# Layer 0's steps put in another order on four engines: gates, roundings and turns half a block sooner

## What was changed

The same steps are issued in another order on all four engines; no step is added or removed. One buffer grows: `sd`, the output factors of a pair, holds four pairs instead of two. In the four rounds TensorE does the third part of the hidden layer and the next block's turn ahead of the first pair's turn, and a pair's gate products ahead of the `down` before; VectorE rounds a block at the end of a round, ahead of the next pair's first product; GpSimd sends a pair ahead of the next block's root. At the start VectorE works out the slots ahead of block 1's statistics, and does `rows(1)` ahead of pair 1's second half; TensorE puts `second(2)` ahead of block 3's turn. The last six pairs are written out one by one.

```diff
# TensorE, the rounds
                 for i in range(1, TAIL):
-                    up(2 * i, 0)
-                    second(i + 2)
-                    up(2 * i, 1)
-                    if block_ok(i + 3):
-                        first(i + 3, 0)
-                    turn_inner(2 * i - 1)
-                    turn_rows(i + 1)
                     up(2 * i + 1, 0)
                     if block_ok(i + 3):
                         first(i + 3, 1)
                     down(2 * i - 1)
                     up(2 * i + 1, 1)
-                    turn_inner(2 * i)
                     if block_ok(i + 3):
                         first(i + 3, 2)
                     if block_ok(i + 4):
                         turn_x(i + 4)
+                    turn_inner(2 * i)
+                    up(2 * i + 2, 0)
                     down(2 * i)
+                    second(i + 3)
+                    if block_ok(i + 4):
+                        first(i + 4, 0)
+                    up(2 * i + 2, 1)
+                    turn_inner(2 * i + 1)
+                    turn_rows(i + 2)
...
# ScalarE, the rounds
                 for i in range(1, TAIL):
-                    gate(2 * i, 0)
-                    gate(2 * i, 1)
-                    quantise(2 * i - 1)
-                    if block_ok(i + 3):
-                        hidden(i + 3, 0)
                     inner_turned(2 * i - 1)
+                    rows_turned(i + 1)
                     gate(2 * i + 1, 0)
-                    rows_turned(i + 1)
+                    gate(2 * i + 1, 1)
                     if block_ok(i + 3):
                         hidden(i + 3, 1)
-                    gate(2 * i + 1, 1)
                     quantise(2 * i)
                     inner_turned(2 * i)
                     if block_ok(i + 3):
                         hidden(i + 3, 2)
                     if block_ok(i + 4):
                         turned(i + 4)
...
+                    gate(2 * i + 2, 0)
+                    quantise(2 * i + 1)
+                    gate(2 * i + 2, 1)
+                    if block_ok(i + 4):
+                        hidden(i + 4, 0)
...
# VectorE, the start and the rounds
                 residual(1)
+                begin.dve_slots(dve, ranks_of_types)
                 statistics(1)
                 inner(0, 0)
-                begin.dve_slots(dve, ranks_of_types)
                 inner(0, 1)
+                inner(1, 0)
                 scales(0)
-                inner(1, 0)
                 residual(2)
+                statistics(2)
+                rows(1)
                 inner(1, 1)
-                statistics(2)
                 scales(1)
-                rows(1)
                 outer(0)
+                inner(2, 0)
+                rows(2)
+                residual(3)
                 for i in range(1, TAIL):
-                    inner(2 * i, 0)
-                    rows(i + 1)
-                    residual(i + 2)
+                    statistics(i + 2)
                     inner(2 * i, 1)
-                    statistics(i + 2)
                     scales(2 * i)
                     inner(2 * i + 1, 0)
-                    outer(2 * i - 1)
                     inner(2 * i + 1, 1)
                     scales(2 * i + 1)
+                    outer(2 * i - 1)
+                    rows(i + 2)
                     outer(2 * i)
...
+                    inner(2 * i + 2, 0)
+                    residual(i + 3)
+                statistics(7)
+                inner(10, 1)
+                scales(10)
...
+                inner(15, 0)
+                inner(15, 1)
+                gate_hidden(0)
+                scales(15)
+                outer(13)
...
# GpSimd
                 for i in range(-1, LAST + 1):
+                    if pair_ok(2 * i - 2):
+                        scatter(2 * i - 2)
                     if block_ok(i + 2):
                         root(i + 2)
                         scale(i + 2)
-                    if pair_ok(2 * i - 2):
-                        scatter(2 * i - 2)
                     if pair_ok(2 * i - 1):
                         scatter(2 * i - 1)
```

More of the change, by code:

```diff
@@ L452, in layer_zero @@
         qs2 = sb("l_qs2", [P, 2, 2], stack=st)
[L453 removed]
+        sd = sb("l_sd", [P, 4, 2], stack=st)
         raw = sb("l_raw", [P, NSH * KF, D], stack=st)
@@ L638, in _ @@
                 turn_x(0)
-                for k in range(NK):
-                    first(0, k)
+                first(0, 0)
+                first(0, 1)
+                first(0, 2)
                 begin.pe_ranks(pe, totals_of_types, ranks_of_types)
@@ L684, in _ @@
                         turn_x(i + 4)
+                    turn_inner(2 * i)
+                    up(2 * i + 2, 0)
                     down(2 * i)
[L686 to L700, removed]
+                    second(i + 3)
[4 more added lines that the diff above has]
+                    turn_rows(i + 2)
+                up(11, 0)
+                up(11, 1)
+                down(9)
+                up(12, 0)
+                turn_inner(10)
+                up(12, 1)
+                up(13, 0)
+                down(10)
+                turn_inner(11)
+                turn_rows(7)
+                down(11)
+                up(13, 1)
+                up(14, 0)
+                up(14, 1)
+                turn_inner(12)
+                down(12)
+                gate_turn()
+                up(15, 0)
+                up(15, 1)
+                turn_inner(13)
+                gate_first(0)
+                down(13)
+                turn_inner(14)
+                gate_first(1)
                 gate_second(0)
-                turn_inner(NP2 - 1)
-                down(NP2 - 1)
+                down(14)
+                turn_inner(15)
+                down(15)
                 sums_of_biases()
@@ L961, in _ @@
                     scales(2 * i + 1)
+                    outer(2 * i - 1)
+                    rows(i + 2)
                     outer(2 * i)
-                for q in range(2 * TAIL, NP2):
-                    inner(q, 0)
-                    if q % 2 == 0 and q // 2 + 1 < NB:
-                        rows(q // 2 + 1)
-                    if q > 2 * TAIL:
-                        outer(q - 2)
-                    if q == 2 * TAIL:
-                        residual(NB - 1)
-                    inner(q, 1)
-                    if q == 2 * TAIL:
-                        statistics(NB - 1)
-                    scales(q)
-                    if q == NP2 - 3:
-                        gate_split()
-                    if q > NP2 - 3:
-                        gate_hidden(q - NP2 + 2)
@@ L979, in _ @@
-                outer(NP2 - 2)
+                    inner(2 * i + 2, 0)
[3 more added lines that the diff above has]
+                scales(10)
+                inner(11, 0)
+                outer(9)
+                inner(11, 1)
+                scales(11)
+                inner(12, 0)
+                inner(12, 1)
+                rows(7)
+                outer(10)
+                scales(12)
+                inner(13, 0)
+                inner(13, 1)
@@ L980, in _ @@
+                outer(11)
+                scales(13)
+                inner(14, 0)
+                gate_split()
+                inner(14, 1)
+                outer(12)
+                scales(14)
+                inner(15, 0)
[3 more added lines that the diff above has]
+                outer(13)
+                gate_hidden(1)
+                outer(14)
                 spread_constants()
-                outer(NP2 - 1)
+                outer(15)
```

99 lines of the change are left out of this document (62 added, 37 removed).

## The computation

```python
def _L0_cond_ref(h, ids, W1, b1, W2, b2, gamma, beta):
    a = relu(h @ W1[ids] + b1[ids]) @ W2[ids] + b2[ids]
    y = h + a
    normed = (y - mean(y)) * rsqrt(var(y) + 1e-5)
    return normed * gamma[ids] + beta[ids]

def _L0_ffn_ref(x, w_gate, w_up, w_down):        # every weight and every input row rounded to integers
    gate = silu(_bitlinear(x, w_gate))
    up = _bitlinear(x, w_up)
    return _bitlinear(gate * up, w_down)

x = x + _L0_ffn_ref(_L0_cond_ref(x, ...), ...)
x = x + _L1_ffn_ref(_L1_cond_ref(x, ...), ...)   # experts by type, attention, mixture of experts
```

## Where the time went without the edit

| what | us |
|---|---|
| median of three runs | 607.19 |
| time of the profiled execution | 606.2 |
| span of the profiled execution | 604.5 |
| layer 0, from the start of the span to layer 1's first transfer | 0 to 142.98 |
| layer 1 | the rest |

### One profiled run, no edit

One profiled execution on the slowest core, in us unless ns is written; L12 is line 12 of the kernel. 1 busy time (PEld: TensorE's weight loads), 2 busy tenths in 40 slices (PEclk: granted clock), 3 DMA queues, 4 the chain that ended last, 5 costly groups with the idle time before them and its releaser, 6 DMA issues.

```text
span 604.5 us, 18659 instructions
## 1 busy us (share of the span) xinstructions
PE 540.7 (89%) x5842; PEld 463.5 (77%) x5853; DVE 398.0 (66%) x1440; ACT 374.2 (62%) x799; POOL 296.7 (49%) x308
## 2 busy tenths in 40 slices
PE   7888888688999979898999998998989789999991
PEld 3555665466999958687888887887778779999991
DVE  6987888983433313366786876869776646668882
ACT  2367777885666523465655666466786577888870
POOL 1366777744000048440285736366476574555541
PEclk9989999889999989999999999999999899999996
DMA  8922999122333211020534202033322122236364
GB/s 281 377 53 96 399 401 389 54 75 81 108 102 103 81 35 45 23 53 3 181 82 162 71 20 59 17 80 77 77 65 60 51 81 72 72 90 195 88 192 135
DMA packets 75774, 70.81 MB, mean 117 GB/s; under 512 B 26802, under 2 KB 63012, under 8 KB 75300
## 3 DMA queue, kind: packets, MB, share of 16 engines
q1 hardware_dynamic: 67968, 55.34, 29.5%
q0 software_dynamic: 6400, 13.19, 6.7%
q10 hardware_dynamic: 1316, 1.15, 0.6%
HBM read 30.19 MB, written 39.46 MB: 115 GB/s over the span
## 4 chain that ended last, share of the span: by engine, by line
PE 44%; issue 6%; DVE 5%; POOL 5%; ACT 1%; DMA 1%; DVEq 1%; ACTq 0%; POOLq 0%
PE u_py L1721 7%; PE u_py L1883 6%; PE u_pz L1864 6%; PE u_pg L1864 3%; PE u_pf L1883 3%; PE u_pg L1764 2%; PE u_pz L1710 2%; PE u_pz L1712 2%; PE u_pz L1711 2%; PE u_pg L1772 2%; POOL rows_dram L1571 1%; PE u_pg L1786 1%; POOL u_eo_ew L1534 1%; PE u_pe L1736 1%; PE u_pf L1742 1%
## 5 line engine op out<-in xcount | busy, mean ns | idle before, releaser
L1581 POOL DMA_INDIRECT y_dram<-u_hh,v_to x71 | 68.1, 960 | 59.8 <-DVE u_hh L2657 47.9
L1571 POOL DMA_INDIRECT rows_dram<-u_row,u_slots x64 | 62.8, 982 | 46.8 <-DVE u_slots L2527 30.3
L1721 PE MATMUL u_py<-cwo,u_hh 128*128 128x128 f32 x512 | 68.4, 280 | 2.6 <-issue 1.7
L1721 PEld LDWEIGHTS u_py<-cwo,u_hh 128*128 128x128 f32 x512 | 63.5, 193 | 7.4 <-issue 4.4
L1883 PE MATMUL u_py<-w,v_h 128*128 x384 | 52.4, 279 | 7.3 <-DVE u_hh L2657 4.0
L2109 ACT ACTIVATE u_hh<-u_pz 128x512 f32<-128x512 f32 x64 | 37.9, 595 | 29.0 <-PE u_pz L1712 25.0
L1864 PE MATMUL u_pz<-v_xT,v_held 128*128 128x128 f32 x384 | 52.7, 283 | 3.2 <-DVE v_h L2637 2.6
L1883 PEld LDWEIGHTS u_py<-w,v_h 128*128 128x128 f32 x384 | 46.6, 191 | 10.0 <-issue 9.9
L2182 ACT ACTIVATE v_held<-w 128x512 f32 x71 | 44.9, 633 | 12.1 <-PE u_pz L1864 3.8
L1864 PEld LDWEIGHTS u_pz<-v_xT,v_held 128*128 128x128 f32 x384 | 48.1, 197 | 4.4 <-issue 3.1
L2189 ACT ACTIVATE v_h<-u_pz,p_bT 128x128 f32<-128x128 f32 x124 | 36.4, 366 | 11.9 <-PE u_pz L1864 10.6
(11 more groups left out here) (386 smaller groups left out, 1494.4 us busy)
## 6 DMA issues: line engine op xcount, KB each, us to landing
rows_dram<-zero SPq DMA_DIRECT2D x1, 17160.0 KB
v_x<-rows_dram SPq DMA_DIRECT2D x71, 65.0 KB
w<-in_mw SPq DMA_DIRECT2D x2, 2048.0 KB
cwt<-in_cw SPq DMA_DIRECT2D x1, 2560.0 KB
xs_dram<-zero SPq DMA_DIRECT2D x1, 2240.0 KB, 12.6
e_xs<-xs_dram SPq DMA_DIRECT2D x35, 64.0 KB, 1.9
eo_dram<-e_y SPq DMA_DIRECT2D x35, 64.0 KB, 1.5
x_dram<-x SPq DMA_DIRECT2D x8, 256.0 KB
```

The costliest lines, as they stand in the source:

```text
L1571: pool.indirect_dma_start(rows_dram, bass.IndirectOffsetOnAxis(ap=slots[:, q, k, u:u + 1], axis=0), row[:, q, k, u, :], None).then_inc(sen ...
L1581: pool.indirect_dma_start(y_dram, bass.IndirectOffsetOnAxis(ap=vto[t % XR][:], axis=0), vy[:, t % XR, :], None).then_inc(v_sent[t % XR], 16)
L1721: last = nc.tensor.matmul(py[:, u * D:(u + 1) * D], hh[:, e % HR, u * P:(u + 1) * P], cwo[:, m * KF + k], start=(k == 0 and u == 0), stop= ...
```

## Expected

No engine is full, so order counts: in the rounds the loop TensorE, gate, rounding, TensorE decides. Start 2.4 plus rounds 2.5 minus last pairs 0.5 gives 4.4 us: 601.8, or 602.8 us beside the median; range 600.0 to 606.2.

## On the chip

The edit saved 0.97% of the run time.

The changed kernel takes **601.05 us** (median of 14 runs, 597.12 to 604.60); the kernel before took 607.20 beside it (14 runs, 603.87 to 613.28). The ratio is **0.9903, 95% interval 0.9881 to 0.9925**: 5.9 us less, between 4.6 and 7.2. The profiled execution took 602.28 us, its span is 600.5.

A forecast was written before the change was run, and what follows sets the result against it.

The forecast's parts named there:

- Rounds: Four rounds between the statistics of blocks 3 and 7: each falls from 13.77 to 13.15 us, 2.5 us won.
- the loop of TensorE and ScalarE: In the rounds, from second through gate and rounding to the next second: longest loop, 13.26 us, taken as 13.15.
- 8.58 us, with a little waiting inside: In the rounds, TensorE's unchanged list from second to the gate of the last half, first term of the 13.26.
- the copy of the turned pair lies bare: In the rounds, ahead of second: this copy is no longer covered, giving back some 1.1 of 1.7 us won.
- GpSimd's loop: In the rounds, GpSimd and VectorE from root through rows to statistics: 12.5 us, its 2.0 us of slack spent.
- the rival of shorter loops: Rounds close as short as GpSimd's, 12.5 us, and last pairs lose nothing: 7.5 us won, 599.7; chance 0.15.
- Start: Up to block 3's statistics: these end at 50.5 to 50.8 instead of 53.14, 2.4 us won.
- the slots alone held pair 0's second half: At the start, VectorE's slots delayed that half by 2.5 us; moving them gains 1.0 us more for block 2's statistics.
- the hazard: In the rounds, VectorE's small scales operation may be held behind GpSimd's addition, making the loop 13.5 us.
- Last pairs: From block 7's statistics to the last rounding, 26.2 us set by VectorE: 0.5 us worse.
- Gate products two pairs ahead cost nothing and gain nothing: In the last pairs, gate products issued earlier change nothing as long as VectorE is the full engine.
- The clock as a rival: TensorE's clock falls inside the rounds, 7.2 us more for a whole round, 610.0 in all; chance 0.05.

The follow-up runs named there:

- e2: The change with TensorE's turn of the round's first pair back ahead of the third hidden part and the turn of x; ratio to the kernel before 0.9995.
- e6: The change with GpSimd's multiply by gamma done once more for each block; not timed, distance between statistics 13.78 us against the change's 12.62.
- e11: The change with GpSimd's sends back behind the next block's root and norm; not timed, distance between statistics 12.63 us against the change's 12.62.
- e3: The change with VectorE's slots back behind block 1's statistics; ratio to the kernel before 0.9908.
- e1: The change with VectorE's rows(i+2) back behind outer and the next pair's first inner; ratio to the kernel before 0.9949.
- e4: The change with the last six pairs in the old order on TensorE, VectorE and the third engine concerned; ratio to the kernel before 0.9911.
- e8: The change with outer(13) ahead of scales(15), both gate_hidden behind, and TensorE's second gate product after pair 15's turn and down(14); ratio to the kernel before 0.9915.
- e5: The change with one more 128x512 copy on ScalarE ahead of each round's first rounding; not timed, distance between statistics 13.11 us against 12.62.
- e9: The change with ScalarE copying the second hidden part ahead of the gate of the round's last half; ratio to the kernel before 0.9908.
- e12: The change with slots behind block 1's statistics, ScalarE's second hidden part sooner and outer(13) ahead of gate_hidden(0); ratio to the kernel before 0.9891.

## Afterwards

### Why the prediction was right, and where it wasn't

The forecast was 602.8, the measured median is 601.05, inside the range of 600.0 to 606.2, and faster was the likeliest outcome. The mechanism of the rounds was right in its main step; the sum of 4.4 us holds three terms, all of them off, against 6.88 in layer 0. That the sum isn't further off is in part luck: the start was taken 0.8 us too high, rounds and last pairs 3.2 too low.

**Rounds: 2.5 forecast, 4.58 measured; the step that failed is the loop of TensorE and ScalarE, 13.26, taken as 13.15.** That the wait for the rounding is what goes, and that the third hidden part and the turn of x fill it, is shown by e2: undo this alone, and the whole gain is gone. The sum of the loop was too long. Its first term, "8.58 us, with a little waiting inside", is 8.15 in the profile after (58.89 to 67.04): 0.43 of it was waiting, not the 0.11 that was taken off. ScalarE's steps follow each other at 0.47 us (67.63, 68.10), where 0.59, the duration of one, was counted. And "the copy of the turned pair lies bare" came to 0.31 us ahead of `down`, not some 1.1. The other two estimates held: e6 leaves 0.1 us of slack in GpSimd's loop, 12.5 as worked out; the sends cost nothing (e11). With 12.62 this came to the rival of shorter loops, which was given 0.15. What neither named is TensorE's own list as the next bound: 12.36 us of work stood in the text and was used as an argument, not as a fourth loop.

**Start: 2.4 forecast, 1.64 measured, for the wrong reason.** The step that failed is "the slots alone held pair 0's second half", which was to give 1.0 us of it. e3, with the slots in their old place and all else new, is at 50.81 against 51.33. The reading behind it was too long as well: in the kernel before the up product of that half was done at 31.48 (31.09 + 0.39) and its `inner` began at 33.48, so the slots held it by 2.0 us at most, not 2.5. The course of the start, though, was followed well: GpSimd idle 1.09 us ahead of root(2) instead of 4.33, block 2 normed at 45.33 + 1.28 = 46.61 (46.4 forecast). What was late next was not VectorE but TensorE (timeline of the change):

```profile
39.33 1.03 POOL L1074 TENSOR_TENSOR l_rs<-l_ve,l_half 128x4 f32<-128x4 f32 x1 [1.09 <-DVE l_ve L867]
49.29 0.69 DVE L854 TENSOR_TENSOR l_y<-l_pa,x 128x512 f32<-128x512 f32 x1 [0.48 <-PE l_pa L538]
```

residual(3) waits for `second(3)`. Part of the 1.64 is the clock: it was 0.88 from 28 to 42 us in the profile before and 1.00 in this one. With the change's start, profiles at 1.00 have block 3 at 51.30 to 51.40 (the change, e1, e4, e8), profiles at 0.88 at 51.91 and 51.95 (e11, e2); e5 and e9 are left out of this, since `second(1)` already began 0.9 and 1.3 us later in them (23.21 and 23.63 instead of 22.30), at a full clock. So some 0.6 us may be the clock's and 1.0 the order's. The place of the slots alone was seen once at each clock: without the move 0.5 us better at the full clock (e3), 0.4 worse at the lower one (e12). The rows under the hazard give a reason for both.

**Last pairs: 0.5 worse forecast, 0.66 better measured.** "Gate products two pairs ahead cost nothing and gain nothing" failed: by e4 the new order as a whole wins 1.67 us up to the last outer. Which of its moves does it wasn't separated; one small operation of `scales` takes 0.92 us in e4 (107.70) and in the kernel before (113.03), where GpSimd's multiply runs, and 0.17 in the change (107.59). The second thing missed is the end. The prediction took the last outer for the end of layer 0 and didn't ask what `outer(13)` behind `scales(15)` does to GpSimd, which sends for 1.26 us each time; these sends took 1.2 of the 1.67 us back.

**The hazard** didn't come in the rounds: the small operation of `scales` took 0.17 us at 66.07 and at 69.80, where one operation of GpSimd ended within 0.05 us of its start and the next began. It came at the start, for which the prediction didn't ask (timeline of the change, VectorE, GpSimd and TensorE's turn of pair 0; then two rows of e3):

```profile
35.63 1.27 POOL L1086 TENSOR_TENSOR l_ng<-l_nm,gb 128x512 f32<-128x512 f32 x1
35.65 1.27 DVE L910 TENSOR_SCALAR l_sc<-l_am 128x2 f32<-128x2 f32 x1
38.02 0.66 PE L575 MATMUL l_pm<-ident,l_mq 128*128 128x128 f32 x4 [0.85 <-ACT l_mq L758]
```

```profile
36.23 0.17 DVE L910 TENSOR_SCALAR l_sc<-l_am 128x2 f32<-128x2 f32 x1
37.60 0.60 PE L575 MATMUL l_pm<-ident,l_mq 128*128 128x128 f32 x4
```

It began 0.02 us behind GpSimd's multiply and was held until that ended; it took 1.27 us instead of 0.17. The Trainium skill, "SBUF — State Buffer", section "Who interferes with whom", says that whoever starts first has the shared ports for the whole instruction; this row agrees. The slots' move did bring this operation forward, from 36.23 in e3 to 35.65, but into GpSimd's multiply, so that pair 0's rounding came later than in e3 and TensorE waited 0.85 us for it. From there e3 is 0.52 us ahead at every step: the second half of the turn 38.21 against 38.73, `second(3)` 45.89 against 46.41, block 3's statistics 50.81 against 51.33. So at the full clock this hold is what the slots' move lost. In e2 and e11, at the lower clock, the operation was held as well (1.28 and 1.24 us), but `second(2)` took 4.47 us there and TensorE turned pair 0 without a wait. This is read from the rows; no run takes the hold alone away.

**The clock as a rival** was given 0.05 and a low clock in the rounds. The change's rounds kept 1.00, but e2 shows that the mechanism is there: one round cost 1.6 us more when TensorE had been busy 3.32 of 6.00 us ahead of it. The price of 7.2 us for a whole round at that clock was not reached; the stretch was 4 us. The Trainium skill, "TensorE: Matmul & The Clock Gate", section "What's actually happening", says that the throttled clock is the default and that activity releases it; that agrees with e2. Why of two executions of one list (e3's and e12's start) only one falls, no run here shows.

### What to carry to other kernels

Where engines run a loop in lists of fixed order, write down every loop that has to close, the busiest engine's own list among them, from start-to-start steps and not from durations, and take the waits out of each; when the longest is cut, the next three may lie within 0.1 us, as here, and further moves in any one of them win nothing. A move at the end of a stage is judged by what ends the stage last, here the queue that sends the results, and not by the last step of the computation. Before a small gain is put down to an edit, compare the granted clock of the same stretch in several profiles.

### What the runs showed of the hardware

- TensorE's clock differed between executions in which its list was the same: with the change's start, from 28 to 42 us, six profiles show 1.00 and five 0.88 (the table without before, e3 and e12). At the lower level the 24 matrix instructions of `second(2)` took 4.30 us, otherwise 2.84.
- A VectorE operation on 128x2 numbers took 0.17 us in most places, and 1.27 us where it began 0.02 us behind a GpSimd multiply on 128x512 (35.65 in the change).
- A send of GpSimd takes 0.96 us and 0.30 until the next, so six in a row take 7.4 us (126.77 to 134.19), and layer 1's first work on GpSimd starts 1.69 us behind the last one (1.69 to 1.71 in thirteen of the fourteen profiles; in e8, where TensorE ends last, 3.13).
